# A Heron step for the second norm's threshold, marks from minima and maxima, and a variance per group

**Trace summary.** How to read it: one execution, slowest core, us unless ns; L and a number is a source line. 1 busy time by engine, 2 the same in 40 slices (tenths; PEclk the granted TensorE clock), 3 DMA queues, 4 the chain that set the end, 5 groups by cost and what they waited for, 6 DMA issues and landing times.

```text
span 92.5 us, 1421 instructions; the slowest of 8 cores (87.3 to 92.5 us)
## 1 busy us (share of the span) xinstructions
PE 73.6 (80%) x377; PEld 53.4 (58%) x377; DVE 61.1 (66%) x306; ACT 42.9 (46%) x95; POOL 26.5 (29%) x60
## 2 busy tenths in 40 slices
PE   5955903999399997698999999899997899999100
PEld 5744904999398571487465875475534576756000
DVE  0299439622833679989999798997998289700600
ACT  5122068011015048057977694377953979043000
POOL 5073000029100939105795313501343031000000
PEclk9999996558859999999999999999999999999985
DMA  1998899999999951000000000091001900299130
GB/s 35 157 143 108 149 335 338 295 159 232 240 213 381 303 135 12 1 0 1 0 4 0 7 4 0 0 385 70 4 0 51 399 3 11 109 372 342 31 67 11
DMA packets 10349, 11.81 MB, mean 128 GB/s; under 512 B 4638, under 2 KB 6430, under 8 KB 10336
## 3 DMA queue, kind: packets, MB, share of 16 engines
q1 hardware_dynamic: 10336, 11.66, 46.7%
HBM read 7.46 MB, written 4.20 MB: 126 GB/s over the span
## 4 chain that ended last, share of the span: by engine, by line
PE 34%; DVE 25%; DMA 14%; SPq 11%; issue 9%; ACT 4%; DVEq 1%
DMA peT<-in_peT 14%; PE bank L1076 8%; PE bank L1044 4%; SPq L306 4%; DVE h L740 3%; DVE terms L834 3%; PE bank L1075 3%; PE bank L1133 3%; ACT o_sb L469 3%; PE bank L1119 2%; DVE first_hit L764 2%; DVE state_in L710 2%; PE bank L1124 2%; PE bank L1058 2%; DVE rs L691 2%
## 5 line engine op out<-in xcount | busy, mean ns | idle before, releaser
L1076 PE MATMUL bank<-wc_sb,stateT 128*128 128x512 f32 x32 | 16.3, 591 | 0.0
L469 ACT ACTIVATE o_sb<-h,h_sum 128x512 f32<-128x512 f32 x17 | 12.2, 717 | 7.6 <-DVE h L740 7.6
L1044 PE MATMUL bank<-BW,peT 128*128 128x160 f32 x64 | 13.7, 382 | 2.3 <-DMA peT<-in_peT 2.3
L1044 PEld LDWEIGHTS bank<-BW,peT 128*128 128x128 f32 x64 | 12.6, 255 | 2.6 <-issue 2.6
L477 ACT ACTIVATE o_sb<-h,out_bias,out_scale 128x512 f32<-128x512 f32 x17 | 12.4, 803 | 2.0 <-POOL out_bias L414 2.0
L740 DVE SCALAR_TENSOR_TENSOR h<-bank,pe_sb 128x512 f32<-128x512 f32 x16 | 11.0, 685 | 1.7 <-PE bank L1076 1.6
L1058 PE MATMUL bank<-pe_u,k_sb 128*128 128x160 f32 x32 | 7.5, 340 | 3.6 <-DVE r_x L625 3.6
L1075 PE MATMUL bank<-w_x,xT 128*128 128x512 f32 x16 | 9.3, 578 | 1.1 <-DVE h L740 0.8
L1058 PEld LDWEIGHTS bank<-pe_u,k_sb 128*128 128x128 f32 x32 | 5.8, 215 | 5.4 <-issue 5.2
L386 POOL TENSOR_SCALAR xT<-xr 128x512 fp32r<-128x512 f32 x3 | 4.5, 1490 | 13.9 <-DMA xr<-in_x_rep 13.9
L432 POOL TENSOR_SCALAR sel<-k_sb,slot_of 128x80 fp32r<-128x80 f32 x13 | 6.2, 495 | 7.1 <-DVE slot_of L818 7.1
(11 more groups left out here) (146 smaller groups left out, 147.4 us busy)
## 6 DMA issues: line engine op xcount, KB each, us to landing
out<-o_sb SPq DMA_DIRECT2D x3, 1024.0 KB
peT<-in_peT SPq DMA_DIRECT2D x4, 512.0 KB, 11.9
pe_sb<-in_pe SPq DMA_DIRECT2D x4, 512.0 KB, 15.2
out<-o_sb SPq DMA_DIRECT2D x1, 640.0 KB
xr<-in_x_rep SPq DMA_DIRECT2D x2, 256.0 KB, 10.1
wc_sb<-in_wc SPq DMA_DIRECT2D x1, 512.0 KB, 8.8
xr<-in_x_rep SPq DMA_DIRECT2D x1, 512.0 KB, 17.5
BW<-in_bw SPq DMA_DIRECT2D x1, 320.0 KB, 3.9
```

The source lines that it names most:

```text
L469: a.activation(o_sb[:, i, :], h1[:, i, :], ACT.Square, bias=h_sum[:, i:i + 1], scale=-float(D), accum_out=h_sq[:, i:i + 1]).then_inc(h_squ ...
L1044: ins = t.matmul(ps_pe(k), peT[:, k, c, :], BW2[:, c, :], start=(c == 0), stop=(c == DC - 1))
L1076: t.matmul(ps_h[i % 2][:, :], stateT[:, g % 2, c * P:(c + 1) * P], CT, start=False, stop=True).then_inc(h_ready, 1)
```

**Timings so far.**

| what | before |
|---|---|
| median of 3 runs | 93.93 us (93.87 to 103.92) |
| profiled execution | 94.41 us |
| its span, slowest core | 92.5 us (cores 87.3 to 92.5) |
| TensorE matmul busy | 73.6 us (80%) |
| VectorE busy | 61.1 us (66%) |
| ScalarE busy | 42.9 us (46%) |
| GpSimd busy | 26.5 us (29%) |
| share of the chain that ended last | TensorE 34%, VectorE 25%, DMA 14% |

**Reference program.**

```python
def _layernorm(x, axis=-1, eps=1e-5):
    m = jnp.mean(x, axis=axis, keepdims=True)
    v = jnp.var(x, axis=axis, keepdims=True)
    return (x - m) / jnp.sqrt(v + eps)
...
x = x_bd                                    # the second norm's output
x_ge = x_ge.at[..., 0, NIB_A].set(_decode_nibble(x, ALU_LO))   # argmax(x[..., base:base+16] > 0.5)
...
x_ge = x_ge.at[..., :, OP_START + OPC_ADD].set(x[..., OPCODE_BASE + OPC_ADD][..., None])
...
mark = x[..., MARK_AX] > 0.5
m_add = mark & (x[..., OP_ADD] > 0.5)
m_sub = mark & ~(x[..., OP_ADD] > 0.5) & (x[..., OP_SUB] > 0.5)
active = (m_add | m_sub).astype(x.dtype)
...
h = h + _L0_attn_ref(_layernorm(h, axis=-1), ...)
h = h + _L0_ffn_ref(_layernorm(h, axis=-1), ...)
```

**Patch.** The first norm's variance: four products with a sum each (one per tile) become one product over the four tiles and one sum, with the factor 1/D moved to the next step; the four tiles of `u` are laid in two banks so that one access reaches them. The second norm: ScalarE takes the root straight from the sum of squares; the threshold is half of one Heron step on that root, and the Newton step for the factor is put behind the first marks (`refine`). The marks: minima and maxima of the first three columns of `h` are made ahead (`weigh_marks`), and each mark is then one comparison; the rows beyond the class tokens are capped by a large negative number. GpSimd makes the split of the opcodes ahead of the output's scale and bias. The core of the diff:

```diff
 # GpSimd, per group
-                pool.wait_ge(root2[3], g)
-                g_.tensor_scalar(out_scale[:, mine], rs2[:, 3, T], 1.0, None, ALU.add)
-                g_.tensor_tensor(out_bias[:, mine], h_neg[:, mine], rs2[:, 3, T], ALU.mult).then_inc(scale_done, 1)
-
+                pool.wait_ge(h_centre, g)
                 g_.tensor_tensor(op_c[:, T, :], ...)
                 pool.wait_ge(op_step, g)
-                g_.tensor_tensor(op_y[:, T, :], op_c[:, T, :], rs2[:, 3, T]...
+                pool.wait_ge(root2[4], g)
+                g_.tensor_tensor(op_y[:, T, :], op_c[:, T, :], rs2[:, 4, T]...
...
                 g_.tensor_tensor(feat[:, T, 5:8:2], op_y[:, T, :], feat[:, T, 4:8:2].bitcast(F32), ALU.subtract).then_inc(op_split, 1)
+                g_.tensor_scalar(out_scale[:, mine], rs2[:, 4, T], 1.0, None, ALU.add)
+                g_.tensor_tensor(out_bias[:, mine], h_neg[:, mine], rs2[:, 4, T], ALU.mult).then_inc(scale_done, 1)
 # ScalarE
             def sqrt2(g):
-                act.wait_ge(ve2_ready, g)
-                a.activation(sd2[:, 0:tiles(g)], ve2[:, 0:tiles(g)], ACT.Sqrt).then_inc(sd2_ready, 1)
+                act.wait_ge(h_squared, h_index(g, tiles(g) - 1) + 1)
+                after(act, thr_ready, g - 1)
+                a.activation(sd2[:, 0:tiles(g)], h_sq[:, own(g)], ACT.Sqrt, bias=eps_col[:, 0:1], scale=1.0 / D ** 3).then_inc(sd2_ready, 1)
 # VectorE, first norm
-                for c in range(TPG):
-                    ins = v.scalar_tensor_tensor(q_prod[:, c, :], u_tile(c)[:, NS:NS + F], 1.0 / D, x_in[:, g - 1, c, :],
-                                                 ALU.mult, ALU.mult, accum_out=q_sum[:, c:c + 1])
-                ins.then_inc(var_summed, 1)
+                u_of_x = u_ps[:, :].rearrange("p (b n) -> p b n", b=2)[:, :, 0:2 * RG].rearrange("p b (k r) -> p b k r", k=2)
+                v.tensor_tensor(q_prod[:, :, :].rearrange("p (b k) f -> p b k f", b=2), u_of_x[:, :, :, NS:NS + F],
+                                x_in[:, g - 1, :, :].rearrange("p (b k) f -> p b k f", b=2), ALU.mult).then_inc(var_made, 1)
+
+            def u_var_sum(g):
+                dve.wait_ge(var_made, g)
+                v.reduce_sum(q_sum[:, :], q_prod[:, :, :], axis=AX.X).then_inc(var_summed, 1)
 # VectorE, second norm (newton2 and h_norm go)
+            def threshold(g):
+                nt, T, mine = tiles(g), slice(0, tiles(g)), own(g)
+                dve.wait_ge(sd2_ready, g)
+                after(dve, scale_done, g - 1)
+                v.reciprocal(rs2[:, 0, T], sd2[:, T]).then_inc(root2[0], 1)
+                dve.wait_ge(root2[0], g)
+                dve.wait_ge(ve2_ready, g)
+                v.scalar_tensor_tensor(rs2[:, 1, T], ve2[:, T], HALF / 2, rs2[:, 0, T], ALU.mult, ALU.mult).then_inc(root2[1], 1)
+                dve.wait_ge(root2[1], g)
+                v.scalar_tensor_tensor(rs2[:, 2, T], sd2[:, T], HALF / 2, rs2[:, 1, T], ALU.mult, ALU.add).then_inc(root2[2], 1)
+                dve.wait_ge(root2[2], g)
+                dve.wait_ge(h_centre, g)
+                v.tensor_tensor(thr[:, T], rs2[:, 2, T], h_neg[:, mine], ALU.subtract).then_inc(thr_ready, 1)
+
+            def refine(g, k):
+                T = slice(0, tiles(g))
+                if k == 0:
+                    v.scalar_tensor_tensor(rs2[:, 3, T], rs2[:, 1, T], -1.0 / HALF, rs2[:, 0, T], ALU.mult, ALU.mult).then_inc(root2[3], 1)
+                else:
+                    dve.wait_ge(root2[3], g)
+                    v.scalar_tensor_tensor(rs2[:, 4, T], rs2[:, 3, T], 1.5, rs2[:, 0, T], ALU.add, ALU.mult).then_inc(root2[4], 1)
+
+            def weigh_marks(g):
+                nt, T, mine = tiles(g), slice(0, tiles(g)), own(g)
+                dve.wait_ge(h_added, h_index(g, nt - 1) + 1)
+                v.tensor_tensor(either[:, T, :], h1[:, mine, 1:2].to_broadcast([P, nt, 2]), h1[:, mine, 1:3], ALU.max).then_inc(either_done, 1)
+                dve.wait_ge(either_done, g)
+                v.tensor_tensor(pre[:, T, :], either[:, T, :], h1[:, mine, 0:1].to_broadcast([P, nt, 2]), ALU.min).then_inc(pre_done, 1)
+                if nt > TPG:
+                    dve.wait_ge(pre_done, g)
+                    v.tensor_tensor(pre[:, TPG, :], pre[:, TPG, :], row_cap.to_broadcast([P, 2]), ALU.min).then_inc(row_capped, 1)
 # VectorE, marks (the old body, shown in the kernel above, goes)
+                v.tensor_tensor(active[:, T], pre[:, T, 1], thr[:, T], ALU.is_gt).then_inc(active_done, 1)
+                refine(g, 0)
                 dve.wait_ge(active_done, g)
                 v.tensor_tensor_scan(active_sum[:, T], ones5[:, T], active[:, T], 0.0, ALU.mult, ALU.add).then_inc(sum_done, 1)
+                refine(g, 1)
+                v.tensor_tensor(masks[:, mine, 0], pre[:, T, 0], thr[:, T], ALU.is_gt).then_inc(add_marked, 1)
+                hits(0)
+                dve.wait_ge(add_marked, g)
+                v.tensor_tensor(masks[:, mine, 1], active[:, T], masks[:, mine, 0].bitcast(F32), ALU.subtract).then_inc(masks_done, 1)
+                for c in range(1, nt):
+                    ins = hits(c)
+                ins.then_inc(hits_done, 1)
```

More of the change, by code:

```diff
@@ L35 @@
 HALF = 0.5
+ROW_CAP = 3e38
 OPC_ADD, ALU_LO, OP_START, NIB_A = 25, 16, 10, 0
@@ L77, in constants @@
     k[:, C_VAR:C_ROW] = wide.var(axis=1).reshape(8, P).T
-    k[:, C_ROW] = i < batch
+    k[:, C_ROW] = np.where(i < batch, ROW_CAP, -ROW_CAP)
     k[NFEAT - 1:PIPE_ROWS:NFEAT, C_ONE] = 1
@@ L140, in vit_layer @@
         var_pe = k_sb[:, C_VAR:C_ROW]
-        row_mask = k_sb[:, C_ROW:C_ONE]
+        row_cap = k_sb[:, C_ROW:C_ONE]
         ntri_bf = sb("ntri_bf", [P, P], BF16)
@@ L177, in vit_layer @@
         q_prod = sb("q_prod", [P, TPG, F])
+        eps_col = sb("eps_col", [P, 1])
         q_sum, ve1, sd1 = sb("q_sum", [P, TPG]), sb("ve1", [P, TPG]), sb("sd1", [P, TPG])
@@ L187, in vit_layer @@
         ve2, sd2, thr = (sb(n, [P, TPG + 1]) for n in ("ve2", "sd2", "thr"))
-        rs2 = sb("rs2", [P, 4, TPG + 1])
+        rs2 = sb("rs2", [P, 5, TPG + 1])
         out_scale, out_bias = sb("out_scale", [P, ALL]), sb("out_bias", [P, ALL])
@@ L192, in vit_layer @@
         op_c, op_y = sb("op_c", [P, TPG + 1, 2]), sb("op_y", [P, TPG + 1, 2])
-        marks, both = sb("marks", [P, TPG + 1, 3]), sb("both", [P, TPG + 1, 2])
+        either, pre = sb("either", [P, TPG + 1, 2]), sb("pre", [P, TPG + 1, 2])
         masks = sb("masks", [P, ALL, 2], F32R)
@@ L212, in vit_layer @@
         delta = sb("delta", [SLOTS, DELTA + 1], BF16)
-        bank = [ctx.enter_context(nc.psum_tensor(f"bank{n}", [P, 512], F32)) for n in range(8)]
+        u_ps = ctx.enter_context(nc.psum_tensor("u_ps", [P, 1024], F32))
+        bank = [u_ps[:, 0:512], u_ps[:, 512:1024]]
+        bank += [ctx.enter_context(nc.psum_tensor(f"bank{n}", [P, 512], F32)) for n in range(2, 8)]
         ps_scan = bank[2]
@@ L241, in vit_layer @@
             sem(n) for n in ("first_hi", "first_split", "x_hi", "x_split", "u_ready", "w_doubled"))
+        var_made = sem("var_made")
         var_summed, var_shifted, ve1_ready, sd1_ready = (sem(n) for n in ("var_summed", "var_shifted", "ve1_ready", "sd1_ready"))
@@ L247, in vit_layer @@
             sem(n) for n in ("h_ready", "h_added", "h_centre", "h_squared", "ve2_ready", "sd2_ready", "scale_done", "o_scaled"))
-        root2 = [sem(f"root2_{n}") for n in range(4)]
-        thr_step, thr_ready, marks_done, row_masked, both_done, masks_done, active_done, sum_done = (
-            sem(n) for n in ("thr_step", "thr_ready", "marks_done", "row_masked", "both_done", "masks_done", "active_done", "sum_done"))
+        root2 = [sem(f"root2_{n}") for n in range(5)]
+        thr_ready, either_done, pre_done, row_capped, add_marked, masks_done, active_done, sum_done = (
+            sem(n) for n in ("thr_ready", "either_done", "pre_done", "row_capped", "add_marked", "masks_done", "active_done", "sum_done"))
         hits_done, max_done, nib_done, op_step, op_done, op_hi, op_split, feat_done, rows_ready = (
@@ L267, in u_tile @@
         def u_tile(c):
-            return bank[0][:, c * RG:(c + 1) * RG] if c < TPG - 1 else bank[1][:, 0:RG]
+            return bank[c // 2][:, (c % 2) * RG:(c % 2 + 1) * RG]
         def ps_pe(k):
@@ L418, in _ @@
                 pool.wait_ge(op_step, g)
-                g_.tensor_tensor(op_y[:, T, :], op_c[:, T, :], rs2[:, 3, T].unsqueeze(2).to_broadcast([P, nt, 2]), ALU.mult
+                pool.wait_ge(root2[4], g)
+                g_.tensor_tensor(op_y[:, T, :], op_c[:, T, :], rs2[:, 4, T].unsqueeze(2).to_broadcast([P, nt, 2]), ALU.mult
                                  ).then_inc(op_done, 1)
@@ L574, in _ @@
             v.memset(mean_ones[:, :], 1.0 / D).then_inc(ones_ready, 1)
+            v.memset(eps_col[:, :], EPS)
             v.memset(ones5[:, :], 1.0)
@@ L673, in u_var_pe @@
                 dve.wait_ge(var_summed, g)
-                v.tensor_tensor(ve1[:, :], q_sum[:, :], var_pe[:, t0:t0 + TPG], ALU.add).then_inc(var_shifted, 1)
```

(36 more changed lines are left out.)

**Estimate beforehand.** VectorE bounds the end of the third and fourth groups; ScalarE, VectorE and TensorE hand work round between first and second. Sum +1.3 - 0.6 - 0.5 - 0.1, about nothing: 94.0 us, range 92.7 to 95.3.

**Effect.** Change in run time: +7.0%.

The change makes the kernel slower: 100.05 us in the median of 5 runs, against 93.93 us, and the ratio of the executions compared is 1.0701 (95% interval 1.0634 to 1.0767). The slowest core's span in the traced execution goes from 92.5 us to 98.0 us, and all eight cores are longer (93.9 to 98.0 us, against 87.3 to 92.5 us). Slow executions (one half of the eight cores longer than the other at a lower clock, or a time over 1.5% above the kernel's fastest) are left out of the ratios; the one traced here is such an execution, but the second trace of the changed kernel, at the end of the experiments, is not, and in it too the clock falls on all eight cores in the second group's stage.

A forecast was written before the change was run, and what follows sets the result against it.

The forecast's parts named there:

- The path of the delay: First group into second: later output scale starts ScalarE's scaling 1.5 us later; next root, VectorE's reciprocal and TensorE's stretch lose about 1.3 us.
- the time that I gave for the new scale: First group, GpSimd: scale made behind the split, at about 43.8 us, where it began at 41.77 us before.
- The step that failed: Second group: the scan at 49.23 us and TensorE's full stretch behind it lose about 1.3 us.
- The gains of 0.6, 0.5 and 0.1 us: Shorter VectorE chain saves 0.6 us in the fourth group, 0.5 us in the third; the variance saves perhaps 0.1 us in all.
- where I had given nothing because TensorE bounds: Second group: TensorE bounds there, so the shorter VectorE chain was given no gain.
- The strongest way to slower that I named: Later groups: late scaling also delays their squares and eats their gains, for 95.3 us; slower by over 2% had chance 0.24.

**Why the prediction was wrong.**

The main cause: the change makes the output's scale later, and the wait that this opens on TensorE in the second group's stage drops its clock from 2.4 to 1.2 GHz for up to 10 us. With only the scale put back early, and all the rest of the change kept, the kernel took 0.999 of the time before (0.984 to 1.014), against 1.070 with the change; with only the scale made late in the kernel before, it took 98.20 and 99.17 us against 93.74 to 95.12 us; and with filler products in TensorE's waits of the changed kernel, no core's clock fell there and the ratio was 1.030.

- **The path of the delay was right.** I said that a later scale makes ScalarE's scaling 1.5 us later, then the root behind it, then VectorE's scaled states, and that TensorE loses 1.3 us. Counted on each core from the start of the class tile's addition (the last tile of the first group), the scaling came 1.62 us later, VectorE's first step on the root 1.35 us, the scaled states 1.85 us and TensorE's product on them 1.61 us. That the first of these is so near to my 1.5 us is in part luck, as the time that I gave for the new scale, 43.8 us against 41.77 us, would have made it 2.0 us. The 0.5 us between the root and the states is a collision that I did not see: the root's small steps, moved later, met GpSimd's split of the inputs, and one step of 128x4 took 0.85 us, where it had taken 0.36 us. With the split moved away it took 0.16 us.
- **The step that failed is that TensorE's full stretch behind the wait loses only about 1.3 us.** I took the stretch to be moved, not slowed, and gave the clock no term. On the slowest core TensorE worked only 0.75 us of the 2 us from 46 us, and from about 47.6 to 57.8 us it had half its clock. All eight cores fell there, but four of them for 6 to 7 us and three for 3 to 4 us. With filler products in those waits the clock stayed up, the states still came late, and the third group began 3.1 us sooner than on four of the changed kernel's cores, 1.5 us sooner than on three others. On the first four the loss of 5.0 us from the class tile to the end is thus 1.9 us of delay and 3.1 us of clock. The slowest core of that trace, which sets its time, had a longer fall and a second one in the fourth group's stage, for 2.5 us more.
- **The gains of 0.6, 0.5 and 0.1 us were too large.** With the scale put back early the eight cores ended 0.63 us sooner than the median core before. Of that, 0.35 us came ahead of the third group's first addition, where I had given nothing because TensorE bounds. The third group, for which I had given 0.5 us, gained nothing: from its first addition to the fourth group's 12.11 us passed, and 12.12 us before. I had said that VectorE bounds its end; with its steps made shorter VectorE waited there for TensorE's product, 0.54 us in the changed kernel. The fourth group gained 0.28 us where I said 0.6 us, though its stretch from the squares to the results went from 3.33 us to 2.88 us (73.61 to 76.49 us on one core). The variance as one product and one sum took 0.62 us instead of 0.55 us, so it gained nothing.
- **The strongest way to slower that I named**, the late scaling delaying the later groups' squares for 95.3 us, is at most a small part of what happened: with the second stage filled, the time from the third group's first addition to the end was 32.75 to 33.09 us on the cores without a fall, against 33.02 us before; the third group alone took 0.3 us longer than with an early scale on most cores (12.44 us against 12.11 us). I had no rival in which the clock falls, though the granted clock stands on the page and TensorE had been at full clock through that stage.

What stays open: why the same wait costs the clock on some cores and not on others. With only a late scale, two cores waited 1.05 and 1.06 us at the same product, and one fell while the other did not. And a second, later fall, in the fourth group's stage, was not removed: it came on one core of eight in the first trace of the changed kernel and three in the second, on four with filler products in the second group's stage and on two with fillers in both stages.

**What to carry to other kernels.**

Before a result is put off, ask which engine consumes it next and what stands behind that use in the engine's order: here the scale of the output was not urgent, but a root that a later group waited for stood behind it on ScalarE. A delay that opens a wait on TensorE must be priced with the clock as well: 1.9 us of delay became 5.0 us on four cores of eight. When small steps of VectorE move, look at what GpSimd runs at their new time.

**What the runs showed of the hardware that was not expected.**

The loss by the clock comes in steps. In the two traces of the changed kernel together, counted from the class tile's addition, the third group's first addition came at 19.34 to 19.43 us on five cores, at 20.80 to 20.98 us on nine and at 21.81 us on two, with nothing between (mean granted clock from 36 to 60 us: 0.93, 0.86 and 0.79). And an idle stretch is not a sure price: with the late scale alone, TensorE worked 0.95 us of 2.00 us on one core and 0.94 us of 2.00 us on another; the first kept a clock of 1.00 in the two microseconds behind it, the second had 0.56.

Nor does every instruction of GpSimd hold up VectorE. With the scale put back early, the root's 128x4 step took 0.16 to 0.17 us on all eight cores while GpSimd ran the first half of its split, with one input; beside the second half, with two inputs, it took 0.85 us in the changed kernel and another such step 1.16 us in the kernel before with a late scale.
